# One part of the input loaded as two transfers of 256 columns, with its statistics and rounding by pieces

## The chip, the cores and the metric

The kernel runs on all 8 cores of one Trainium2 chip, one image of the batch on each core. The metric is the device time in microseconds (us) of the slowest core.

## The reference, cut to what matters

Each image is 256 channels by 1024 pixels, in float32. Two attention blocks follow each other.

```python
# block 0
xn  = group_norm(x, 32 groups) * gn_w + gn_b      # statistics over 8 channels x 1024 pixels
q, k, v = qkv_w @ xn                              # 256 x 1024 each, 8 heads of 32 channels
k   = softmax(k, over the pixels)
att = k @ v.T                                     # per head
y   = x + proj_w @ (att.T @ q) + proj_b
# block 1
yn  = group_norm(y, 8 groups) * gn1_w + gn1_b
q, k, v = w_qkv @ yn
q   = softmax(q, over the channels of a head); k = softmax(k, over its other axis)
out = w_out @ (per-head attention) + b_out
result = y + group_norm(out, 8 groups) * gn2_w + gn2_b
```

## The kernel before

The 256 channels are two halves of 128 partitions, c = 0 and 1, and the 1024 pixels are two chunks of 512 columns, j = 0 and 1; part (c,j) of x is one transfer. SyncE issues the loads in the order x(0,0), x(0,1), the k and v weights of half 0, x(1,0), x(1,1), the k and v weights of half 1, and then the other weights. VectorE takes the statistics of each part of x as it lands (BATCH_NORM_STATS2), TensorE averages them over the groups with a constant matrix, and GpSimd raises the variance to the power -0.5. The norm's scale is then multiplied into the weights, not into x, so the first matmul of k (`k0`) waits for the statistics of half 0 and for the weights of half 0. Weights and x are split into a rounded part (`_hi`, by ScalarE or VectorE) and a rest (`_lo`), and each product is three matmuls. Until then TensorE runs matmuls whose results nobody reads (`keep_awake`, `keep_awake_wide`): three wide ones before the group average of half 0 and four after it.

Of the kernel before, what the change touches and what calls it, by code (L numbers as in the profile page):

```python
# [23 lines left out]
ACT = mybir.ActivationFunctionType  # L24
# [3 lines left out]
P = 128  # L28
# [3 lines left out]
HB = P // D  # L32
NT = N // P
BANK = 512
NJ = N // BANK
TJ = NT // NJ
EPS = 1e-5
GROUP_X, GROUP_YO = C // 32, C // 8
X, Y, O = range(3)
# [10 lines left out]
def two_attention_blocks(nc, x, vectors, w0_kv, w0_q, w0_proj, w1_qkv, w1_out, out):  # L50
    with ExitStack() as ctx:
        def sb(name, shape, dt=F32):
            return ctx.enter_context(nc.sbuf_tensor(name, shape, dt))

        def sem(name):
            return ctx.enter_context(nc.semaphore(name))

        def sem_grid(name):
            return [[sem(f"{name}_{s}{c}") for c in range(CH)] for s in "xyo"]
# [21 lines left out]
        xs = sb("xs", [P, CH, N])  # L81
        x_hi = sb("x_hi", [P, CH, N], F32R)
# [42 lines left out]
        o_sums = sb("o_sums", [P, 3])  # L125
        sum_scratch = sb("sum_scratch", [P, 2, BANK])
        o_cross = sb("o_cross", [P, 2])
        gn_raw = sb("gn_raw", [P, 3, CH, NJ, 6])
        gn_chan = sb("gn_chan", [P, 3, CH, 3])
        gn_shift = sb("gn_shift", [P, 3, CH])  # L130
        gn_var = sb("gn_var", [P, 3, CH])
# [3 lines left out]

        psum = ctx.enter_context(nc.psum_tensor("psum", [P, 8, BANK], F32))

# [30 lines left out]

        x_loaded = [[sem(f"x_loaded{c}{j}") for j in range(NJ)] for c in range(CH)]
        w0_loaded = [sem(f"w0_loaded{c}") for c in range(CH)]  # L170
        vecs_loaded, w0q_loaded, p0_loaded, w1_loaded, wo_loaded = (sem(s) for s in (
            "vecs_loaded", "w0q_loaded", "p0_loaded", "w1_loaded", "wo_loaded"))
        stored = sem("stored")

        const_step, ident_ready, avg_x_ready, avg_yo_ready, half_neg_ready, eps_ready = (sem(s) for s in (
# [3 lines left out]
        gn_stats, gn_moments, gn_grouped, gn_var_ready, gn_shift_ready, gn_rstd_ready, gn_ready = (sem_grid(s) for s in (  # L179
            "gn_stats", "gn_moments", "gn_grouped", "gn_var_ready", "gn_shift_ready", "gn_rstd_ready", "gn_ready"))  # L180

        yn_ready, yn_hi_ready = ([sem(f"{s}{j}") for j in range(NJ)] for s in ("yn_ready", "yn_hi_ready"))
        x_hi_ready, x_lo_ready, yn_lo_ready = ([[sem(f"{s}_ready{c}{j}") for j in range(NJ)] for c in range(CH)] for s in ("x_hi", "x_lo", "yn_lo"))
        y_ready = sem("y_ready")
# [16 lines left out]
        ctx_ready, n_hi_ready, n_lo_ready = sem("ctx_ready"), sem("n_hi_ready"), sem("n_lo_ready")  # L201
        o_scaled, o_summed, result_ready = sem("o_scaled"), sem("o_summed"), [[sem(f"result_ready{h}{j}") for j in range(NJ)] for h in range(CH)]

        chunk = lambda j: slice(j * BANK, (j + 1) * BANK)
        head = lambda b: slice(b * D, (b + 1) * D)
        tile = lambda t: slice(t * P, (t + 1) * P)
        col = lambda v, c: vecs[:, v, c:c + 1]
# [4 lines left out]
        @block.sync  # L212
        def _(sp):
            for c in range(CH):
                for j in range(NJ):
                    sp.dma_start(xs[:, c, chunk(j)], x[c, :, chunk(j)]).then_inc(x_loaded[c][j], 16)
                sp.dma_start(w0[:, c, :], w0_kv[:, c, :]).then_inc(w0_loaded[c], 16)
            sp.dma_start(w0q[:, :, :], w0_q).then_inc(w0q_loaded, 16)
            sp.dma_start(p0[:, :, :], w0_proj).then_inc(p0_loaded, 16)
            sp.dma_start(w1[:, :, :], w1_qkv).then_inc(w1_loaded, 16)  # L220
            sp.dma_start(wo[:, :, :], w1_out).then_inc(wo_loaded, 16)
            for h, j in ((0, 0), (0, 1), (1, 1)):

                sp.wait_ge(result_ready[h][j], 1)
                sp.dma_start(out[h, :, chunk(j)], result[:, h, chunk(j)]).then_inc(stored, 16)
            sp.wait_ge(stored, 16 * CH * NJ)

        @block.tensor
        def _(pe):
# [20 lines left out]
            def k0(h, j, c, w_part, x_part, start=False):  # L250
                return pe.matmul(k0_bank(h, j), lhsT=w_part[:, c, tile(h)], rhs=x_part[:, c, chunk(j)],  # L251
                                 start=start, stop=c == CH - 1 and w_part is w0_lo)

            def k0_first_half():

                for h in range(CH):
                    pe.wait_ge(k_hi_ready, h + 1)
                    for j in range(NJ):
                        pe.wait_ge(x_hi_ready[0][j], 1)
                        k0(h, j, 0, w0_hi, x_hi, start=True)  # L260
                for j in range(NJ):
                    pe.wait_ge(x_lo_ready[0][j], 1)
                    for h in range(CH):
                        k0(h, j, 0, w0_hi, x_lo)
                pe.wait_ge(k_lo_ready, 1)
                for j in range(NJ):
                    for h in range(CH):
                        k0(h, j, 0, w0_lo, x_hi)
# [68 lines left out]
            group_average(X, 0)  # L337
            keep_awake_wide(WIDE_X)
            k0_first_half()

            pe.wait_ge(gn_ready[X][0], 2)
# [135 lines left out]
            def context(g, units):  # L477
                for u in units:
                    _, t0, n = UNITS[u]
                    pe.wait_ge(v1_ready, u + 1)  # L480
                    pe.wait_ge(k1_ready, u + 1)
                    for t in range(t0, t0 + n):
                        mm = by_heads(ctx_ps(g), v1_t[:, g, t, :], k1[:, g, t, :], t)
                if t == NT - 1:
                    mm.then_inc(ctx_mm, 1)
# [35 lines left out]
            for u in range(A_UNITS):  # L521
                _, t0, n = UNITS[u]
                for t in range(t0, t0 + n):
                    mm = kv(0, t, 1)
                mm.then_inc(kv_mm, 1)
# [49 lines left out]
        def _(dve):  # L575
            def statistics(s, c, j, src):
                dve.bn_stats(gn_raw[:, s, c, j, :], src).then_inc(gn_stats[s][c], 1)  # L577

            def aggregate(s, c):
                dve.wait_ge(gn_stats[s][c], NJ)  # L580
                dve.bn_aggr(gn_chan[:, s, c, 0:2], gn_raw[:, s, c, :, :]).then_inc(gn_stats[s][c], 1)

            def bias(s, c):

                return y_bias[:, c:c + 1] if s == Y else col(V_BO, c)

            def moments(s, c):

                mean, var, neg = (gn_chan[:, s, c, n:n + 1] for n in range(3))
                dve.wait_ge(gn_stats[s][c], NJ + 1)  # L590
                if s != X:
                    dve.tensor_tensor(mean, mean, bias(s, c), ALU.add).then_inc(gn_stats[s][c], 1)
                    dve.wait_ge(gn_stats[s][c], NJ + 2)
                dve.tensor_scalar(neg, mean, -1.0, None, ALU.mult).then_inc(gn_moments[s][c], 1)
                dve.scalar_tensor_tensor(var, mean, mean, var, ALU.mult, ALU.add).then_inc(gn_moments[s][c], 1)
# [32 lines left out]
            def x_statistics(c, j):  # L628
                dve.wait_ge(x_loaded[c][j], 16)
                statistics(X, c, j, xs[:, c, chunk(j)])  # L630

            def x_low(c, j):
                dve.wait_ge(x_hi_ready[c][j], 1)
                dve.tensor_tensor(x_lo[:, c, chunk(j)], xs[:, c, chunk(j)], x_hi[:, c, chunk(j)].bitcast(F32), ALU.subtract).then_inc(x_lo_ready[c][j], 1)

            def k0_weights_high(h):
# [8 lines left out]
                                         ALU.mult, ALU.subtract).then_inc(done, 1)  # L645


            for j in range(NJ):
                x_statistics(0, j)
            aggregate(X, 0)  # L650
            moments(X, 0)
            dve.wait_ge(vecs_loaded, 16)
            x_low(0, 1)
# [191 lines left out]
        def _(act):  # L845
# [6 lines left out]
            def x_round(c, j):  # L852

                act.wait_ge(x_loaded[c][j], 16)
                act.activation(x_hi[:, c, chunk(j)], xs[:, c, chunk(j)], ACT.Copy).then_inc(x_hi_ready[c][j], 1)  # L855

            def w0_round(c, cols, done):

                act.wait_ge(w0_loaded[c], 16)
                act.wait_ge(gn_ready[X][c], 1)  # L860
                act.activation(w0_hi[:, c, cols], w0[:, c, cols], ACT.Copy, scale=gn_scale[:, X, c:c + 1]).then_inc(done, 1)  # L861

            act.dma_start(vecs[:, :, :], vectors).then_inc(vecs_loaded, 16)
            for c in range(CH):
                if c == 0:
                    for j in range(NJ):
                        x_round(0, j)
                if c == 1:
                    w0_round(c, k_cols, k_hi_ready)
                w0_round(c, v_cols, v_hi_ready)  # L870
                if c == 0:
                    for j in range(NJ):
                        x_round(1, j)
# [224 lines left out]
```

## Time and profile before

| | before |
|---|---|
| time, median of 3 (lowest to highest) | 77.13 us (76.99 to 77.2) |
| time of the profiled execution | 76.91 us |
| span of its slowest core, core 3 | 75.2 us |
| spans of cores 0 to 7 | 73.0, 73.2, 75.0, 75.2, 73.3, 73.1, 72.7, 73.0 us |
| PE busy on core 3 | 63.0 us (84%) |
| DVE busy on core 3 | 46.5 us (62%) |
| ACT busy on core 3 | 33.0 us (44%) |
| transfers on the SyncE queue | 1872 packets, 3.93 MB |

A span runs from a core's first to its last instruction; the time of an execution holds a little more than the span of its slowest core. PE is TensorE's matmuls, DVE is VectorE, ACT is ScalarE, POOL is GpSimd, SPq is the issue of transfers by SyncE. The chain of waits follows the work that ended last back from its end, at each step to what released it.

### The profile page before, as it was taken

How to read it: one execution, taken by the hardware profiler on the slowest of the kernel's cores; microseconds unless marked ns; L12 is line 12 of the kernel's file. 1: busy time of each engine (PE TensorE's matmuls, PEld its weight loads, DVE VectorE, ACT ScalarE, POOL GpSimd, SP SyncE). 2: the span in 40 equal slices, each digit the busy share in tenths (PEclk: the TensorE clock that was granted, in tenths of full speed). 3: DMA queues.
4: the chain of work that ended last, by engine and by line, in shares of the span. 5: the costliest groups of instructions: out<-in, count | busy, mean ns of one | idle time of the engine just before them, and what ended most of it. 6: DMA issues, size and time to landing. Idle time of an engine off the chain costs nothing.

```text
span 75.2 us, 1643 instructions; the slowest of 8 cores (72.7 to 75.2 us)
## 1 busy us (share of the span) xinstructions
PE 63.0 (84%) x649; PEld 53.1 (71%) x649; DVE 46.5 (62%) x124; ACT 33.0 (44%) x64; POOL 23.8 (32%) x44
## 2 busy tenths in 40 slices
PE   0792999999999998999999999999999899963000
PEld 0770878996999958787887998999995557853000
DVE  0126599366953341757698266798997882898710
ACT  3423071040897602753193052199976512074900
POOL 6460215387000791000306020008976300013600
PEclk9999999999999999999999999999999999999555
DMA  0969999200000000000000000000000000000183
GB/s 8 253 53 258 302 390 336 78 0 0 0 9 0 0 9 0 0 9 0 4 0 0 0 0 0 0 0 0 0 9 0 4 9 0 0 0 0 71 341 146
DMA packets 2167, 4.30 MB, mean 57 GB/s; under 512 B 368, under 2 KB 368, under 8 KB 2160
## 3 DMA queue, kind: packets, MB, share of 16 engines
q1 hardware_dynamic: 1872, 3.93, 17.4%
q10 hardware_dynamic: 288, 0.27, 1.0%
q8 instruction: 5, 0.08, 0.5%
q14 instruction: 2, 0.02, 0.1%
HBM read 3.15 MB, written 1.05 MB: 56 GB/s over the span
## 4 chain that ended last, share of the span: by engine, by line
PE 74%; DVE 9%; DMA 7%; ACT 3%; issue 1%; SPq 1%; DVEq 0%
PE psum L472 16%; PE psum L251 8%; PE psum L414 8%; PE psum L298 8%; DMA xs<-x 7%; PE psum L364 4%; PE psum L493 4%; DVE gn_raw L577 4%; PE psum L390 3%; PE psum L248 3%; PE psum L371 3%; PE psum L448 2%; PE psum L461 2%; PE psum L326 2%; PE psum L497 2%; PE psum L239 2%
## 5 line engine op out<-in xcount | busy, mean ns | idle before, releaser
L1009 POOL TENSOR_TENSOR gn_rstd<-gn_var,half_neg 128x1 f32<-128x1 f32 x6 | 3.3, 554 | 23.8 <-DVE gn_var L599 23.8
L472 PE MATMUL psum<-w_hi,yn_hi 128*128 128x256 f32 x32 | 9.4, 293 | 0.0
L472 PE MATMUL psum<-w_hi,yn_lo 128*128 128x256 f32 x32 | 9.0, 282 | 0.0
L472 PE MATMUL psum<-w_lo,yn_hi 128*128 128x256 f32 x32 | 9.0, 281 | 0.0
L472 PEld LDWEIGHTS psum<-w_hi,yn_hi 128*128 128x128 f32 x32 | 6.0, 188 | 0.2
L472 PEld LDWEIGHTS psum<-w_lo,yn_hi 128*128 128x128 f32 x32 | 6.1, 189 | 0.0
L577 DVE BATCH_NORM_STATS2 gn_raw<-xs 128x6 f32<-128x512 f32 x4 | 2.7, 689 | 5.5 <-DMA xs<-x 5.5
L577 DVE BATCH_NORM_STATS2 gn_raw<-psum 128x6 f32<-128x512 f32 x7 | 4.9, 698 | 1.8 <-PE psum L414 1.0
L472 PEld LDWEIGHTS psum<-w_hi,yn_lo 128*128 128x128 f32 x32 | 6.0, 187 | 0.0
L1046 POOL TENSOR_TENSOR w_lo<-w,w_hi 128x768 fp32r<-128x768 f32 x2 | 3.6, 1812 | 6.3 <-ACT w_hi L884 6.3
L1057 POOL TENSOR_TENSOR q_lo<-q_exp,q_hi 128x512 fp32r<-128x512 f32 x2 | 2.5, 1294 | 7.4 <-ACT q_hi L927 7.4
L298 PE MATMUL psum<-w_hi,x_hi 128*128 128x256 f32 x16 | 4.9, 305 | 0.0
L1060 POOL TENSOR_TENSOR k<-k_exp,k_rsum 128x256 f32<-128x256 f32 (+1 forms) x5 | 4.0, 791 | 2.0 <-DVE k_rsum L772 1.8
L298 PE MATMUL psum<-w_hi,x_lo 128*128 128x256 f32 x16 | 4.5, 283 | 0.0
L298 PE MATMUL psum<-w_lo,x_hi 128*128 128x256 f32 x16 | 4.5, 282 | 0.0
L861 ACT ACTIVATE w_hi<-w,gn_scale 128x256 fp32r<-128x256 f32 x3 | 1.4, 504 | 6.8 <-DVE gn_scale L614 6.8
L908 ACT ACTIVATE ys<-psum 128x512 f32<-128x512 f32 x4 | 2.4, 598 | 4.5 <-DVE gn_raw L577 4.5
L680 DVE COPY v_t<-psum 128x512 f32<-128x512 f32 x4 | 2.8, 692 | 2.5 <-PE psum L298 2.4
L855 ACT ACTIVATE x_hi<-xs 128x512 fp32r<-128x512 f32 x4 | 2.4, 622 | 3.1 <-DMA xs<-x 3.1
L248 PE MATMUL psum<-x_hi 128*128 128x512 f32 x7 | 3.7, 670 | 0.0
L493 PE MATMUL psum<-q_hi,n_hi 128*128 128x512 f32 x8 | 3.4, 422 | 0.3 <-ACT n_hi L923 0.3
L1013 POOL TENSOR_TENSOR x_lo<-xs,x_hi 128x512 fp32r<-128x512 f32 x2 | 2.6, 1277 | 3.3 <-ACT x_hi L855 3.3
(158 smaller groups left out, 176.4 us busy)
## 6 DMA issues: line engine op xcount, KB each, us to landing
xs<-x SPq DMA_DIRECT2D x4, 256.0 KB, 5.9
w<-w_qkv SPq DMA_DIRECT2D x1, 768.0 KB, 9.1
out<-result SPq DMA_DIRECT2D x3, 256.0 KB, 2.3
w<-w_kv SPq DMA_DIRECT2D x2, 256.0 KB, 7.1
w0q<-w_q SPq DMA_DIRECT2D x1, 256.0 KB, 8.0
p<-w_proj SPq DMA_DIRECT2D x1, 256.0 KB, 8.1
wo<-w_out SPq DMA_DIRECT2D x1, 256.0 KB, 9.1
out<-result ACTq DMA_DIRECT2D x1, 256.0 KB, 2.6
```

Of the source, the lines that this page charges most:

```text
L248: pe.matmul(wide_ps, lhsT=x_hi[:, 0, 0:P], rhs=x_hi[:, 0, chunk(0)], start=True, stop=True)
L251: return pe.matmul(k0_bank(h, j), lhsT=w_part[:, c, tile(h)], rhs=x_part[:, c, chunk(j)], start=start, stop=c == CH - 1 and w_part is w0_lo)
L298: mm = pe.matmul(v0_bank(t), lhsT=x_part[:, c, tile(t)], rhs=w_part[:, c, v_cols], start=c == 0 and t % 2 == 0 and x_part is x_hi and w_pa ...
L364: mm = pe.matmul(dst[head(b), :], lhsT=lhs[:, head(b)], rhs=rhs[:, head(b)], start=t == 0, stop=t == NT - 1, tile_position=(0, b * D), ski ...
L414: mm = pe.matmul(y_bank(h, j), lhsT=m_part[:, c, tile(h)], rhs=x_part[:, c, chunk(j)], start=first and c != h, stop=last and c == h)
L472: mm = pe.matmul(kv_bank(g, t), lhsT=y_part[:, c, tile(t)], rhs=w_part[:, c, g * KV:(g + 1) * KV], start=c == 0 and t % 2 == 0 and y_part ...
L493: pe.matmul(o_bank(h, j), lhsT=n_hi[:, g, tile(h)], rhs=q_part[:, g, chunk(j)], start=g == 0 and q_part is q1_hi, stop=False)
L577: dve.bn_stats(gn_raw[:, s, c, j, :], src).then_inc(gn_stats[s][c], 1)
L680: dve.tensor_copy(v0_t[:, 2 * p:2 * p + 2, :].rearrange("p s c -> p (s c)"), psum[:, 4 + p, :]).then_inc(v0_ready, 1)
L1009: pool.tensor_tensor(gn_rstd[:, s, c:c + 1], gn_var[:, s, c:c + 1], half_neg[:, :], ALU.pow).then_inc(gn_rstd_ready[s][c], 1)
L1046: pool.tensor_tensor(w1_lo[:, c, :], w1[:, c, :], w1_hi[:, c, :].bitcast(F32), ALU.subtract).then_inc(w1_lo_ready, 1)
L1060: pool.tensor_tensor(by_head(k1[:, g, t:t + n, :]), by_head(k1_exp[:, g, t:t + n, :]), k1_rsum[:, g, t:t + n, :].unsqueeze(3).broadcast_to ...
```

## The change

Part (0,1) of x becomes two transfers of 256 columns, each with a semaphore of its own. VectorE takes the statistics of channel half 0 in four operations of 256 columns (two on x(0,0), one on each new piece), and the aggregate reads four sets of six numbers in place of two. ScalarE rounds x(0,1) in two operations of 256 columns, each after its piece; whoever reads that rounded part now waits for both.

```diff
+PIECE = BANK // 2
+        x_raw = sb("x_raw", [P, 2 * NJ, 6])
+        x_quarter_loaded = [sem(f"x_quarter_loaded{k}") for k in (2, 3)]
+        quarter = lambda k: slice(k * PIECE, (k + 1) * PIECE)
@@ SyncE
             for c in range(CH):
                 for j in range(NJ):
-                    sp.dma_start(xs[:, c, chunk(j)], x[c, :, chunk(j)]).then_inc(x_loaded[c][j], 16)
+                    if (c, j) == (0, 1):
+                        for k in (2, 3):
+                            sp.dma_start(xs[:, 0, quarter(k)], x[0, :, quarter(k)]).then_inc(x_quarter_loaded[k - 2], 16)
+                    else:
+                        sp.dma_start(xs[:, c, chunk(j)], x[c, :, chunk(j)]).then_inc(x_loaded[c][j], 16)
                 sp.dma_start(w0[:, c, :], w0_kv[:, c, :]).then_inc(w0_loaded[c], 16)
@@ TensorE, k0_first_half
                     for j in range(NJ):
-                        pe.wait_ge(x_hi_ready[0][j], 1)
+                        pe.wait_ge(x_hi_ready[0][j], 1 + j)
@@ VectorE, moments
-                dve.wait_ge(gn_stats[s][c], NJ + 1)
+                dve.wait_ge(gn_stats[s][c], (2 * NJ if (s, c) == (X, 0) else NJ) + 1)
@@ VectorE
+            def x_quarter_statistics(k):
+                if k < 2:
+                    dve.wait_ge(x_loaded[0][0], 16)
+                else:
+                    dve.wait_ge(x_quarter_loaded[k - 2], 16)
+                dve.bn_stats(x_raw[:, k, :], xs[:, 0, quarter(k)]).then_inc(gn_stats[X][0], 1)
+
             def x_low(c, j):
-                dve.wait_ge(x_hi_ready[c][j], 1)
+                dve.wait_ge(x_hi_ready[c][j], 2 if (c, j) == (0, 1) else 1)
@@
-            for j in range(NJ):
-                x_statistics(0, j)
-            aggregate(X, 0)
+            for k in range(2 * NJ):
+                x_quarter_statistics(k)
+            dve.wait_ge(gn_stats[X][0], 2 * NJ)
+            dve.bn_aggr(gn_chan[:, X, 0, 0:2], x_raw[:, :, :]).then_inc(gn_stats[X][0], 1)
             moments(X, 0)
@@ ScalarE
+            def x_round_quarter(k):
+                act.wait_ge(x_quarter_loaded[k - 2], 16)
+                act.activation(x_hi[:, 0, quarter(k)], xs[:, 0, quarter(k)], ACT.Copy).then_inc(x_hi_ready[0][1], 1)
+
                 if c == 0:
-                    for j in range(NJ):
-                        x_round(0, j)
+                    x_round(0, 0)
+                    for k in (2, 3):
+                        x_round_quarter(k)
```

## Rows read from the trace of the kernel before

**Rows 1.** Chain of waits of core 3, the slowest (start, us, what).
```profile
0.80 0.38 SPq L216
1.18 0.05 issue
1.23 4.96 DMA xs<-x
...
6.21 0.70 DVE gn_raw L577
...
7.51 0.59 PE psum L239 x2
```

**Rows 2.** Chain of waits of core 2, whose span is 75.0 us.
```profile
1.23 0.42 SPq L216
1.65 0.05 issue
1.70 7.02 DMA w<-w_kv
8.71 0.03 issue
8.74 0.36 DVE w_hi L638
```

**Rows 3.** Timeline of core 3 (start, us, engine, line, operation).
```profile
9.18 0.60 DVE L638 TENSOR_SCALAR w_hi<-w,gn_rstd,vecs 128x128 fp32r<-128x128 f32 x2 [0.68 <-POOL gn_rstd L1009]
```

## The prediction

> Where the change acts, the kernel is bound by what lets the first k matmul start: from there TensorE is busy nearly without a gap, so a shift of that start reaches the end. On core 3, the slowest, the last to arrive is part (0,1) of x: its transfer is issued at 1.23 us and takes 4.96 us to land, then come its statistics, 0.70 us, and the group average at 7.51 [rows 1]. The weights of half 0 are multiplied from 9.18 us on, released by the norm's power [rows 3].
>
> The change takes half of the last statistics off this chain: only 256 columns are left behind the last landing, so about 0.70 / 2 = 0.35 us goes, less some 0.05 us (an estimate) for the fixed part of an operation and the longer aggregate: 0.30 us. ScalarE's shorter rounding is beside the chain. Against it stands one more issue on SyncE, 0.42 us as its neighbour took [rows 2], ahead of the last 256 columns and of the weights. These transfers take 5 to 7 us, so most of that delay should vanish in their queueing; I put 0.1 us on x's landing. Core 3 is then about 0.2 us shorter.
>
> But core 2, only 0.2 us behind, waits for another thing: its chain runs through the weights of half 0, issued at 1.70 and landing at 8.71 us, and VectorE multiplies them at once [rows 2]. It gains nothing from the statistics, and pays what the extra issue and the smaller rows add to that landing, 0 to 0.42 us; I put 0.1 us. The slowest core then ends at about 75.0 + 0.1 = 75.1 us against 75.2, so the sum is -0.1 us or less, which is no change.
>
> The strongest way to the other side: the whole issue reaches the weights' landing on core 2, 75.0 + 0.42 = 75.4 us, which makes the time about 77.4 us.
>
> I predict 77.05 us, with a range of 76.65 to 77.5 us. Chances: faster 0.30, within 0.3% 0.42, slower 0.28.

## The result and the profile after

The changed kernel is slower.

| | before | after |
|---|---|---|
| time, median of 6 each (lowest to highest) | 77.12 us (76.99 to 78.31) | 77.99 us (77.45 to 79.08) |
| ratio after / before, 95% interval | | 1.011 (1.008 to 1.015) |
| profiled execution, spans of cores 0 to 7 | 73.0, 73.2, 75.0, 75.2, 73.3, 73.1, 72.7, 73.0 us | 74.8, 73.8, 75.8, 75.9, 74.6, 75.1, 75.9, 76.0 us |

Two cores stood above 74.5 us before, and seven do now. The ratios leave out executions over 1.5% above the fastest of their kernel or with one die (four cores) slow, and on the chip of the first four experiments that drops seven of thirteen of the kernel before and none of three kernels beside it, so the ratios there come out too large, and the medians of all executions are given with them.

From the page of the slowest core, core 7: the span, the statistics of channel half 0, TensorE's granted clock in tenths by 40 slices, the packets of the SyncE queue, and two of the groups of transfers (KB of one, us from issue to landing).

```profile
span 76.0 us, 1647 instructions; the slowest of 8 cores (73.8 to 76.0 us)
...
PEclk9999955999999999999999999999999999999655
...
q1 hardware_dynamic: 2016, 3.93, 17.4%
...
L645 DVE BATCH_NORM_STATS2 x_raw<-xs 128x6 f32<-128x256 f32 x4 | 1.5, 423 | 5.0 <-DMA xs<-x 5.0
...
w<-w_kv SPq DMA_DIRECT2D x2, 256.0 KB, 6.3
xs<-x SPq DMA_DIRECT2D x2, 128.0 KB, 4.5
```

A statistics operation of 256 columns takes 0.42 us where one of 512 took 0.70, so the work on the last piece did get shorter. New is the 5 5 in the clock's row: for some 3 us TensorE was granted half its clock. (The row of the kernel before, of its core 3, shows no 5 there, and yet matmuls of that core ran at half speed too, as the durations below show.) The same number of bytes now goes in 144 packets more (2016 against 1872).

The chain of waits of core 6 (start, us, what) answers to [rows 2], the chain through the weights.

```profile
1.71 0.42 SPq L222
...
2.17 7.01 DMA w<-w_kv
...
9.21 0.36 DVE w_hi L653
...
9.61 2.50 PE psum L259 x5
```

The weights are issued at 2.17 us in place of 1.70, and they need as long as on core 2 before (7.01 against 7.02), so they land at 9.18 us. The latest landing before was 8.71 us, on core 2, and that core's moved to 9.15 us. There the whole issue arrived at the end of the transfer (0.44 us on core 2).

The chain of core 3 answers to [rows 1].

```profile
1.23 4.48 DMA xs<-x
...
5.73 0.81 DVE x_raw L645 x2
...
7.14 0.60 DVE x_lo L649
7.75 0.21 DVE gn_var L607
...
8.02 0.56 POOL gn_rstd L1031
...
8.69 0.36 DVE w_hi L653
```

On this core VectorE multiplies the first weights at 8.69 us, where it did at 9.18 [rows 3]. Of these 0.49 us about 0.2 come from the shorter statistics and 0.1 from an earlier landing of x; the rest is that TensorE was already at full speed when it took the group average (0.39 us for 0.59). Its span is still 75.9 us against 75.2. TensorE's timeline of core 3 (start, us, engine, line, operation; a group of four matmuls of 512 columns takes about 0.9 us from its start to the next group's at full speed, and about 1.9 us at half), first before, then after:

```profile
7.97 2.05 PE L248 MATMUL psum<-x_hi 128*128 128x512 f32 x4
9.82 1.91 PE L251 MATMUL psum<-x_hi,w_hi 128*128 128x512 f32 x4
11.53 1.15 PE L251 MATMUL psum<-x_lo,w_hi 128*128 128x512 f32 x4
12.52 1.07 PE L251 MATMUL psum<-x_hi,w_lo 128*128 128x512 f32 x4
...
18.86 0.46 PE L291 MATMUL psum<-w,gn_off 128*32 128x32 f32 x32
```

```profile
7.44 1.17 PE L256 MATMUL psum<-x_hi 128*128 128x512 f32 x4
9.09 2.02 PE L259 MATMUL psum<-x_hi,w_hi 128*128 128x512 f32 x4 [0.47 <-DVE w_hi L653]
10.91 1.86 PE L259 MATMUL psum<-x_lo,w_hi 128*128 128x512 f32 x4
12.60 1.09 PE L259 MATMUL psum<-x_hi,w_lo 128*128 128x512 f32 x4
...
18.98 0.46 PE L299 MATMUL psum<-w,gn_off 128*32 128x32 f32 x32
```

Before, TensorE was still at half speed in the unread matmuls and rose at about 11.5 us. After, it had risen by 7.4 us (1.17 us for the four unread ones), and fell again at the start of the real ones: nearly all of the first eight k matmuls ran at half speed, and the third group starts at 12.60 us where it started at 12.52. The lead of 0.7 us at the first k matmul was gone eight matmuls later. Windows of core 3 after (PE busy, granted clock, share of the DMA engines, GB/s) show the fall:

```profile
8.50:9.00 0.50, 0.12 (x1) 1.00 0.98 356
9.00:9.50 0.50, 0.41 (x1) 0.67 1.04 381
9.50:10.00 0.50, 0.50 (x2) 0.50 1.22 377
...
12.50:13.00 0.50, 0.50 (x3) 0.92 0.71 180
```

The clock took away the lead, but it does not explain the whole of this core's 0.7 us. The value offset (lines 291 and 299) starts only 0.12 us later than before. The rest comes behind it. The chain of core 3 has VectorE's last operation on the result, first before, then after:

```profile
70.89 0.74 DVE result L842
```

```profile
71.22 0.74 DVE result L858
```

That is 0.33 us later, so 0.21 us were added between the two points (the stall described below). The span ends 3.57 us after this operation before, and 3.94 us after it now: the last store landed 0.37 us later. Over the eight cores of each of the eight traces this last piece lies anywhere between 3.27 and 4.35 us, in every kernel.

All eight cores, from the profiled executions. "To L291" is the time from the first k matmul to the first matmul of the value offset (line 291 before, 299 after), the same work on every core.

| core | last of x(0,1) lands, before / after | weights of half 0 land | first k matmul | to L291 | span |
|---|---|---|---|---|---|
| 0 | 4.2 / 6.3 us | 7.7 / 8.9 us | 8.13 / 9.77 us | 8.53 / 8.73 us | 73.0 / 74.8 us |
| 1 | 4.8 / 4.7 | 7.9 / 7.7 | 8.36 / 8.09 | 8.51 / 8.87 | 73.2 / 73.8 |
| 2 | 4.8 / 4.7 | 8.7 / 9.2 | 9.14 / 9.58 | 9.73 / 9.65 | 75.0 / 75.8 |
| 3 | 6.2 / 6.1 | 8.4 / 7.5 | 9.82 / 9.09 | 9.04 / 9.89 | 75.2 / 75.9 |
| 4 | 4.4 / 4.8 | 8.3 / 7.5 | 8.70 / 8.42 | 8.53 / 8.90 | 73.3 / 74.6 |
| 5 | 4.4 / 6.0 | 7.8 / 9.2 | 8.21 / 9.57 | 8.53 / 8.84 | 73.1 / 75.1 |
| 6 | 4.3 / 4.6 | 7.3 / 9.2 | 7.97 / 9.61 | 8.35 / 9.74 | 72.7 / 75.9 |
| 7 | 4.3 / 6.1 | 7.6 / 8.1 | 7.98 / 9.13 | 8.68 / 9.87 | 73.0 / 76.0 |

The cores with the longest spans are those in which "to L291" is over 9 us: two before, four after. On two of the four, cores 2 and 6, the first weights waited for their landing. On cores 3 and 7, the slowest, the weights had landed (7.5 and 8.1 us) and waited for the norm's power, behind x's landing at 6.1 us. In the mean over the cores the last of x(0,1) landed at 5.4 us, where it did at 4.7 before. The later issue of the second piece does not explain all of that: on cores 3, 5 and 7 the first piece too, still issued at 1.23 us, landed only at 5.6 to 5.8 us. Split in three, the mean of the eight cores grew by 1.19 us up to the value offset, by 0.22 us from there to VectorE's last operation, and by 0.26 us in the last store. The time goes by the slowest core only, and there the shares are others: the latest start of the value offset moved from 18.87 to 19.35 us, 0.48 us. These are one execution each.

A second, smaller loss comes later. VectorE's timeline of core 1 in front of the group average of y's first half, before and then after:

```profile
32.55 0.20 DVE L581 BATCH_NORM_AGGREGATE gn_chan<-gn_raw 128x2 f32<-128x12 f32 x1
32.85 0.16 DVE L592 TENSOR_TENSOR gn_chan<-gn_chan,y_bias 128x1 f32<-128x1 f32 x1
...
33.33 0.22 DVE L595 SCALAR_TENSOR_TENSOR gn_chan<-gn_chan 128x1 f32<-128x1 f32 x1
```

```profile
32.68 0.20 DVE L589 BATCH_NORM_AGGREGATE gn_chan<-gn_raw 128x2 f32<-128x12 f32 x1
33.39 0.16 DVE L600 TENSOR_TENSOR gn_chan<-gn_chan,y_bias 128x1 f32<-128x1 f32 x1 [0.52 <-DVE gn_chan L589]
...
33.66 0.21 DVE L603 SCALAR_TENSOR_TENSOR gn_chan<-gn_chan 128x1 f32<-128x1 f32 x1
```

From the aggregate to the last of these small operations it is 0.98 us for 0.78. The bias add starts 0.72 us (0.71 to 0.72) after the aggregate on all eight cores, where it was 0.30. TensorE waits for this average in the middle of y's matmuls, and that stage takes 7.56 us for 7.37 (core 3).

### The profile page after: what moved, and what is told of

Its sections match the earlier page's. It is cut to its first block, busy times and chain, and to the rows that moved or that the text cites. A ratio compares the mean times of both kernels' runs of the same rounds, so it can differ in the third digit from the quotient of the medians.

```text
span 76.0 us, 1647 instructions; the slowest of 8 cores (73.8 to 76.0 us)
## 1 busy us (share of the span) xinstructions
PE 63.0 (83%) x649; PEld 52.7 (69%) x649; DVE 46.4 (61%) x126; ACT 33.1 (44%) x65; POOL 23.8 (31%) x44
## 3 DMA queue, kind: packets, MB, share of 16 engines
q1 hardware_dynamic: 2016, 3.93, 17.4%
## 4 chain that ended last, share of the span: by engine, by line
PE 70%; DVE 12%; DMA 6%; ACT 3%; issue 2%; POOL 1%; SPq 0%; DVEq 0%
PE psum L480 16%; PE psum L259 10%; PE psum L306 8%; PE psum L422 7%; DMA xs<-x 6%; PE psum L372 4%; PE psum L501 4%; DVE gn_raw L585 3%; PE psum L398 3%; PE psum L379 3%; PE psum L456 2%; PE psum L469 2%; PE psum L334 2%; PE psum L505 2%; PE psum L461 1%
## 5 line engine op out<-in xcount | busy, mean ns | idle before, releaser
L645 DVE BATCH_NORM_STATS2 x_raw<-xs 128x6 f32<-128x256 f32 x4 | 1.5, 423 | 5.0 <-DMA xs<-x 5.0
L607 DVE TENSOR_SCALAR gn_var<-psum 128x1 f32<-128x1 f32 x6 | 1.7, 283 | 3.3 <-PE psum L247 3.2
L953 ACT ACTIVATE q_exp<-psum,q_negmax 128x1024 f32<-128x1024 f32 x2 | 2.2, 1108 | 3.0 <-DVE q_negmax L765 3.0
```

## The experiments

Theory 1, the loads: one more transfer ahead of the weights makes the last of x and the weights land later, and TensorE, idle in between, runs the first real matmuls at half speed on more cores. Theory 2, the work: the smaller operations of VectorE and ScalarE, and what they shift, cost the time. The first four kernels ran on one chip, where the kernel before took 77.50 us (median of 13, from 76.22 to 78.72), the last two on another, where it took 77.21 us (median of 13, from 76.66 to 77.67). The times expected were reckoned from the 77.12 us of the first measurement, so the differences say more than the times.

### The split load alone (split_load_only)

```diff
 # the kernel before, with
+for k in (2, 3): sp.dma_start(xs[:, 0, quarter(k)], x[0, :, quarter(k)]).then_inc(x_quarter_loaded[k - 2], 16)
-dve.wait_ge(x_loaded[0][1], 16)     # the same in act
+dve.wait_ge(x_quarter_loaded[0], 16); dve.wait_ge(x_quarter_loaded[1], 16)
```

> Only the load is changed: x's part (0,1) comes as two transfers of 256 columns, and whoever needs it waits for both; statistics and rounding stay at 512 columns. Loads theory (the two transfers make the last piece of x and the weights of half 0 land later, so the first k matmul starts later and at half speed on more cores): slower than before by 0.4 to 0.9 us, at least 3 of 8 cores have x or these weights landing later than 8.8 us or x later than 5.5 us, and VectorE's gap between the aggregate and the bias add of y's first half stays at 0.30 us. Work theory (the smaller operations of VectorE and ScalarE cost the time): within 0.2 us of before.

Measured: 78.74 us (4 executions), ratio 1.027 (1.022 to 1.033). By the medians it is 1.24 us slower, a ratio of 1.016, and more than expected. On five of eight cores x lands later than 5.5 us or the weights later than 8.8; the gap stays at 0.30 us. TensorE's timeline of the slowest core, core 0 (76.7 us):

```profile
9.72 2.08 PE L258 MATMUL psum<-x_hi,w_hi 128*128 128x512 f32 x4 [0.98 <-DVE w_hi L649]
11.59 1.91 PE L258 MATMUL psum<-x_lo,w_hi 128*128 128x512 f32 x4
13.30 1.79 PE L258 MATMUL psum<-x_hi,w_lo 128*128 128x512 f32 x4
```

The weights landed at 9.29 us, and nearly all of the twelve k matmuls ran at half speed. The load alone is enough for the slowdown.

### The smaller work alone (split_work_only)

```diff
 # the changed kernel, with x's part (0,1) loaded as before
-for k in (2, 3): sp.dma_start(xs[:, 0, quarter(k)], ...)
+sp.dma_start(xs[:, c, chunk(j)], x[c, :, chunk(j)]).then_inc(x_loaded[c][j], 16)
-wait_ge(x_quarter_loaded[k - 2], 16)
+wait_ge(x_loaded[0][1], 16)
```

> Only the work is changed: one transfer of 512 columns for x's part (0,1), as before, with the statistics of half 0 in four operations of 256 columns and the rounding in two. Loads theory: the landings are those of before, and what is left of the slowdown is the 0.42 us longer gap of VectorE in front of y's first bias add (0.72 us for 0.30), worth about 0.2 us, so 77.1 to 77.4 us. Work theory: the whole 0.9 us, 77.8 to 78.1 us.

Measured: 77.64 us (10 executions), ratio 0.996 (0.987 to 1.006), by the medians 0.14 us slower: no difference that this many runs can see, and far from the 0.9 us of Theory 2. The long gap is there, as VectorE's timeline of core 5 shows:

```profile
35.05 0.20 DVE L584 BATCH_NORM_AGGREGATE gn_chan<-gn_raw 128x2 f32<-128x12 f32 x1
35.76 0.16 DVE L595 TENSOR_TENSOR gn_chan<-gn_chan,y_bias 128x1 f32<-128x1 f32 x1 [0.51 <-DVE gn_chan L584]
```

So the gap belongs to VectorE's program and not to the load, and it isn't the main cause. Theory 2 falls as the main cause; the 0.2 us that the gap adds to the path on every core are 0.3% of the time, which this interval cannot exclude.

### One small transfer more, all else as before (one_small_issue_more)

```diff
 # the kernel before, with
+pad = sb("pad", [16, 256])
+if c == 0: sp.dma_start(pad[:, :], x[0, 0:16, 0:256]).then_inc(pad_loaded, 16)
 sp.dma_start(w0[:, c, :], w0_kv[:, c, :]).then_inc(w0_loaded[c], 16)
```

> The kernel before, with one small transfer more (16 rows of 1 KB into a buffer that nobody reads) issued by SyncE between x's part (0,1) and the weights of half 0. It moves the weights' issue from 1.70 to about 2.17 us, with x's landing and all work as before. If the later issue is the cost: 77.4 to 77.9 us, the weights landing 0.2 to 0.5 us later than before. If the smaller rows or the work are: 77.0 to 77.3 us.

Measured: 78.22 us (4 executions), ratio 1.020 (1.014 to 1.027). By the medians it is 0.72 us slower, a ratio of 1.009: the time is above the range expected, the difference within it. The chain of core 2, the slowest with 76.6 us:

```profile
1.71 0.42 SPq L219
...
2.17 7.00 DMA w<-w_kv
...
9.20 0.36 DVE w_hi L642
```

Sixteen rows of 1 KB that no computation waits for are enough. Neither x's smaller rows nor its later landing (latest 5.2 us here) is needed for the slowdown, only one transfer more in front of the weights. On six cores "to L291" is over 9 us (9.35 to 10.59). TensorE stood idle for the weights on only two of the six, cores 2 and 3, and these have the longest spans (76.6 and 75.7 us). On the other four it went straight from the unread matmuls, already at half speed, to the real ones; their spans are 74.5 to 75.0 us. So the late weights explain the slowest cores, and not every core that ran at half speed.

### The second piece on ScalarE's queue (second_piece_on_scalar_queue)

```diff
 # the changed kernel, with
-for k in (2, 3): sp.dma_start(xs[:, 0, quarter(k)], ...)
+for k in (2,): sp.dma_start(xs[:, 0, quarter(k)], ...)
+act.dma_start(xs[:, 0, quarter(3)], x[0, :, quarter(3)]).then_inc(x_quarter_loaded[1], 16)
 act.dma_start(vecs[:, :, :], vectors).then_inc(vecs_loaded, 16)
```

> The changed kernel, with the second piece of x's part (0,1) issued by ScalarE at 0.8 us and not by SyncE, so that SyncE issues the weights of half 0 at 1.70 us as before. If the loads cost time by the one more issue ahead of the weights (0.42 to 0.47 us), the time falls to 77.1 to 77.4 us and the weights land by 8.7 us on all cores; if by the smaller rows of 1 KB and their packets, it stays at 77.7 to 78.2 us.

Measured: 77.96 us (4 executions), ratio 1.017 (1.011 to 1.023), by the medians 0.46 us slower, a ratio of 1.006. The chain of the slowest core, core 5 (76.3 us):

```profile
1.70 7.49 DMA w<-w_kv
...
9.22 0.36 DVE w_hi L653
```

With the issue back at 1.70 us the weights still land at 9.19 us on this core: the transfer takes 0.5 us longer. Over the eight cores they land at 7.85 us in the mean, no later than before. The expectation that they land by 8.7 us on all cores missed. The time of 77.96 us lies where the smaller rows were to put it, but the difference of 0.46 us lies between the two expectations and decides for neither; and the kernel with the small transfer has no smaller rows in x and is slower all the same. What the two share is one transfer more on its way ahead of or beside the weights. Whether its issue or its packets delay them was not separated, and here the small vectors were issued later as well.

### The changed kernel beside one with more unread matmuls (changed_again, more_warm_ups)

```diff
 # changed_again: the changed kernel; more_warm_ups: with
-WIDE_STATS, WIDE_X = 3, 4
+WIDE_STATS, WIDE_X = 6, 8
```

> The changed kernel as it is, beside the kernel before on this chip and as the base of the run with more warm-up matmuls. Both theories: slower than before by 0.4 to 1.2 us. If the smaller statistics give nothing back, it stands as far from before as the split load alone did (1.2 us); if they give back what the prediction had put on them, 0.3 us less than that.

> The changed kernel with more unread matmuls in the waits of the front: six wide ones in place of three before the group average of half 0, and eight in place of four after it. Loads, statistics and rounding stay as changed. If most of what a late landing costs is TensorE running the first k and v matmuls at half speed after it stood idle, then TensorE is at full speed when the weights come: the first twelve k matmuls take about 3.3 us on every core in place of 4.2 to 5.4 us on half of them, cores of 75 to 76 us come down to 73.8 to 74.8 us, and the time falls below that of before, to 75.8 to 76.8 us. If the late landing itself is the cost (rival), the time does not fall: the start of the first k matmul is as late as before on the late cores and later on the others, and it stays within 0.3 us of the changed kernel or above.

Measured: the changed kernel 78.48 us (5 executions), ratio 1.014 (1.002 to 1.025), by the medians 1.016; with more unread matmuls 1.002 (0.997 to 1.007). Both against the same runs of the kernel before. The kernel with more unread matmuls ran eleven times. In five executions one core or two neighbouring ones took 79.5 to 81.3 us, which puts its median over all eleven at 77.99 us; the six that its ratio uses took 76.88 to 77.99 us, all below the five of the changed kernel (78.02 to 78.82 us). Core 1, the slowest of both, in TensorE's timeline, first the changed kernel (76.7 us), then with more unread matmuls (75.4 us):

```profile
8.88 2.06 PE L256 MATMUL psum<-x_hi 128*128 128x512 f32 x4
10.73 1.91 PE L259 MATMUL psum<-x_hi,w_hi 128*128 128x512 f32 x4
12.44 1.68 PE L259 MATMUL psum<-x_lo,w_hi 128*128 128x512 f32 x4
13.96 1.09 PE L259 MATMUL psum<-x_hi,w_lo 128*128 128x512 f32 x4
```

```profile
8.63 2.06 PE L256 MATMUL psum<-x_hi 128*128 128x512 f32 x8
10.53 1.07 PE L259 MATMUL psum<-x_hi,w_hi 128*128 128x512 f32 x4
11.44 1.07 PE L259 MATMUL psum<-x_lo,w_hi 128*128 128x512 f32 x4
12.34 1.07 PE L259 MATMUL psum<-x_hi,w_lo 128*128 128x512 f32 x4
```

The weights land late in both (10.0 and 9.5 us) and the first k matmul starts within 0.2 us, but "to L291" is 8.28 us for 9.57. In the second kernel it is 8.15 to 8.28 us on all eight cores, so none runs its first matmuls at half speed. The expected fall to 75.8 to 76.8 us did not come, since every core now starts late (9.1 to 10.5 us, behind the unread matmuls), but in these six the slowdown against the kernel before is no longer measurable. That shows what the half speed costs the changed kernel. It does not show that half speed is all that sets it apart from the kernel before, which ran at half speed on two cores itself and was not tried with more unread matmuls. With all eleven executions it is no better kernel than the one before.

The profiled executions side by side (landings of weights over the eight cores; one execution each, so the means are rough). The trace of the kernel before was not taken with the first four kernels; on their chip the smaller work alone, whose loads are those of before, is the nearest to compare with.

| kernel | ratio to before, and by the medians | weights land, mean / latest | last of x(0,1), latest | cores with "to L291" over 9 us |
|---|---|---|---|---|
| before | 1 | 7.96 / 8.7 us | 6.2 us | 2 |
| smaller work alone | 0.996, 1.002 | 7.55 / 8.6 | 6.4 | 2 |
| changed | 1.011, 1.011 | 8.41 / 9.2 | 6.3 | 4 |
| changed, again | 1.014, 1.016 | 8.19 / 10.0 | 7.6 | 2 |
| second piece on ScalarE's queue | 1.017, 1.006 | 7.85 / 9.2 | 6.0 | 4 |
| one small transfer more | 1.020, 1.009 | 8.20 / 9.2 | 5.2 | 6 |
| split load alone | 1.027, 1.016 | 8.28 / 9.5 | 7.3 | 5 |
| changed, more unread matmuls | 1.002, 1.010 | 8.00 / 9.5 | 7.3 | 0 |

## Why the prediction was wrong

The prediction gave 77.05 us with 76.65 to 77.5 us and no change as the likeliest; the kernel took 77.99 us, 1.1% slower (0.8 to 1.5%). The main cause is the one transfer more in SyncE's queue, ahead of x's last columns and of the k and v weights of channel half 0. On a chip where the kernel before took 77.50 us by the median of thirteen executions (76.22 to 78.72 us), the kernel before with nothing but one small transfer more, between x and these weights, 16 rows of 1 KB that nobody reads, took 78.22 us, 0.9% more (four executions, 78.06 to 78.44 us). The split of the load alone took 78.74 us, 1.6% more (four, 78.46 to 78.92 us). The smaller statistics and roundings alone took 77.64 us (ten, 76.38 to 78.76 us), which is no measurable difference. So the load is shown to be the cause. That one transfer more is enough for it rests on a smaller difference, with three of the thirteen executions of the kernel before as slow.

- "The shorter statistics take 0.30 us off the chain of the core that waits for x." Right in kind, and a little less in size. From the landing of the last of x to the group average it was 1.33 us on core 3 before (6.18 to 7.51), and after the change 1.12 us on core 0 (6.35 to 7.47) and 1.10 us on core 3 (6.1 to 7.20): 0.2 us. On core 3 the last of x landed about as early as before (6.1 us), and the first k matmul came 0.7 us sooner; but the time is that of the slowest of eight cores, and other cores were now as late.
- "Most of the extra issue of 0.42 us vanishes in the queueing; 0.1 us on the landing of x and 0.1 us on the weights." This step failed. Over the eight cores the mean landing of the weights moved from 7.96 to 8.41 us, 0.45 us, and the latest from 8.7 to 9.2 us, with the transfer as long as before on the latest core (7.01 us against 7.02). The last of x's second half of the columns landed at 5.4 us in the mean in place of 4.7, and at 6.0 us or later on four cores in place of one. The slowest core, core 7, was one of these: x landed there at 6.1 us, where it did at 4.3, and its weights, at 8.1 us, were not what it waited for. There the first half of these columns, whose issue at 1.23 us had not moved, landed only at 5.8 us, so a late issue is not all that holds x up. Another execution of the changed kernel, on another chip, had the weights at 8.19 us in the mean and at 10.0 us at the latest. The prediction named the full issue as the way to the other side and gave it 77.4 us, so it was too small even there; its own terms, 0.2 us above a span of 75.2 us, make 77.3 us.
- "From the first k matmul on TensorE is busy nearly without a gap, so a shift of that start reaches the end." This failed too. TensorE does not run at one speed there. Its four unread matmuls ended at 7.24 us on core 2, it then stood idle for 2.34 us, and the weights' matmuls began with the granted clock at 0.50, the lower level of 1.2 GHz, until about 12.5 us. The same stretch of work, from the first k matmul to the matmuls of the value offset some 9 us later, took 9.65 to 9.89 us on the four cores so hit, all of 75.8 to 76.0 us, and 8.35 to 8.68 us on six of eight cores before. On core 3 the first k matmul came 0.7 us earlier than before, and the value offset 0.12 us later. With more unread matmuls in those waits, all cores ran this stretch in 8.15 to 8.28 us, although the weights landed as late as 9.5 us. Six of that kernel's eleven executions took 76.88 to 77.99 us, against 78.02 to 78.82 us for the changed kernel on the same chip. In the other five one core or a pair took 79.5 to 81.3 us. The kernel before was not run with more unread matmuls, so how much of the gain it would share is open.
- The trace before had shown this already. Core 4 started its first k matmul at 8.70 us and had a span of 73.3 us, core 2 started at 9.14 us and had 75.0 us. A difference of 0.44 us at the start and of 1.7 us at the end can't be a shift, and the prediction read both cores' chains without asking for it.
- What the prediction did not look for: two VectorE instructions more move a stall of VectorE. In front of y's first bias add it waits 0.72 us after the aggregate in place of 0.30 on every core, and the stage of y's matmuls takes 0.19 us more. It appears with the smaller work alone and not with the split load alone, so it belongs to VectorE's program. From the value offset to VectorE's last operation all eight cores take longer for it, 53.00 us in the mean against 52.78.
- How this adds up. The slowest core's span grew by 0.8 us, from 75.2 us (core 3) to 76.0 us (core 7). Up to the value offset core 7 is 0.14 us behind what core 3 was before (19.00 against 18.86 us), from there to VectorE's last operation 0.27 us (with the stall in it), and in the landing of the last store 0.39 us (3.96 against 3.57 us). The core that was latest at the value offset, core 6 with 19.35 us against 18.87 us before, ended at 75.9 us with a store of 3.48 us. So part of the difference between these two executions is which core drew a late store. That piece varies from 3.27 to 4.35 us in all the kernels traced, and whether the change bears on it was not tested.

The Trainium skill (TensorE: Matmul & The Clock Gate, section "Part 1: The HAM clock gate (the "warmup" mystery)") gives two states, 1.2 GHz when idle or cold and 2.4 GHz when busy. The trace agrees: two groups of four matmuls of 512 columns start 1.87 us apart with the clock at 0.50 on core 2 (9.58 and 11.45 us), and 0.92 us apart at full speed on core 1 (9.45 and 10.37 us).

What stays open: why x landed late on three cores whose first piece was issued as early as before, which one execution cannot tell from chance; and whether the later landing of the weights comes from SyncE's issue or from the transfer itself. With the second piece issued by ScalarE, so that SyncE issued the weights at 1.70 us again, they landed at 9.19 us on the slowest core all the same, though at 7.85 us in the mean, and the kernel was 0.6% slower by the medians (77.96 us against 77.50). And whether the smaller statistics gave back part of the loss: the split load alone stood 1.24 us above the kernel before and the whole change 0.87 us in one measurement and 1.27 us in another, on different chips, which does not tell them apart. Last, why some cores run the unread matmuls and then the real ones at half speed without TensorE standing idle for the weights: with the small transfer more that was so on four of the six cores at half speed, with spans of 74.5 to 75.0 us, while the two that stood idle took 75.7 and 76.6 us.

## What to carry to other kernels

In the front of a kernel whose first real matmuls wait for loads, count a transfer more ahead of the critical one as a later landing by its whole issue (here 0.42 us of issue, and 0.45 us in the mean landing of the one pair of executions compared), even where transfers take 7 us to land. Read TensorE's speed on both sides of such a wait, by the durations of matmuls of one shape on several cores: a start 0.4 us later cost 1.7 us at the end where the matmuls behind the wait ran at half speed. The time is that of the slowest of eight cores, so a change that helps one core and makes another's landing later is judged by the latter. Thirteen executions of the kernel before spread over 2.5 us here, so four of another kernel show a difference of 1.2 us well and one of 0.5 us hardly.

## What was not expected of the hardware

- The record of the granted clock is not enough. With the load split and nothing else changed, core 0 shows a granted clock of 1.00 from 6 to 14 us, and yet four k matmuls of 512 columns take 2.08 us there, as they do at 0.50 on core 2 of the changed kernel (2.07 us). The Trainium skill warns of it (TensorE: Matmul & The Clock Gate, section "Seeing it yourself": clock events in the trace "have been observed to be unreliable"), and this trace agrees. The durations of the matmuls are the surer sign.
- A stall of VectorE of 0.2 to 0.4 us sits at a place of its instruction stream that moves with the number of instructions ahead of it. Among the small operations behind y's first aggregate the longest extra gap is ahead of the third before (0.48 us from the bias add to it), ahead of the second with only the load split, which has one wait more (0.46 us for 0.19), and ahead of the first with the smaller work (0.71 us for 0.30). What causes it was not tried.
- Sixteen rows of 1 KB in front of the weights cost a kernel of 77.50 us 0.72 us by the medians. Whether their place in the queue matters was not tried.
- With fourteen unread wide matmuls in place of seven, a pair of neighbouring cores took 80.0 to 81.3 us in four of eleven executions, with mean granted clocks of 0.80 to 0.82, while the other cores kept 0.95 or more. None of the 18 executions of the kernel before and of the changed kernel on that chip shows a core below 0.94. Why was not tried.
